# One of three off-diagonal pairs gets its transposed panel from a second layout of adj by DMA and ScalarE

**Profiler page.** The page is one execution under the profiler, slowest core; times in us unless marked ns, Lnnn a source line. Parts: engine busy times, 40 slices in busy tenths (PEclk is TensorE's granted clock), DMA queues, the critical chain, the costliest instruction groups (busy, mean ns, idle before and its releaser), DMA issues. The chain is left out here.

```text
span 2811.4 us, 38601 instructions
## 1 busy us (share of the span) xinstructions
PE 2545.4 (91%) x11485; PEld 1904.8 (68%) x11485; DVE 2455.2 (87%) x4300; ACT 1410.4 (50%) x1842; POOL 1523.1 (54%) x943
## 2 busy tenths in 40 slices
PE   3999999999999999659994799999999999999997
PEld 2666766767676777646663677777777777777775
DVE  7888888888888888968779899999999999999986
ACT  3222222223222232137774676676666667766765
POOL 1888688687868775438775113333333333333335
PEclk8999999999999999669997899999999999999998
DMA  6777677677767763125552787777677767777742
GB/s 231 263 264 266 245 266 264 247 266 255 265 249 265 256 248 106 35 66 150 138 148 80 282 333 246 263 252 255 247 261 251 254 251 253 256 258 257 260 173 60
DMA packets 203020, 631.52 MB, mean 225 GB/s; under 512 B 14737, under 2 KB 118241, under 8 KB 137313
## 3 DMA queue, kind: packets, MB, share of 16 engines
q1 hardware_dynamic: 198722, 627.96, 63.6%
q10 hardware_dynamic: 4128, 1.61, 0.3%
HBM read 620.56 MB, written 8.95 MB: 224 GB/s over the span
## 5 line engine op out<-in xcount | busy, mean ns | idle before, releaser
L1359 POOL TENSOR_TENSOR h<-h,cb 128x512 f32<-128x512 f32 x256 | 430.1, 1681 | 812.8 <-ACT h L1307 622.2
L516 POOL TENSOR_TENSOR accP<-accP,prod 128x512 f32<-128x512 f32 x450 | 765.7, 1702 | 133.7 <-DVE e_rows L540 84.3
L1370 DVE TENSOR_TENSOR lo<-raw,hi 128x1024 fp32r<-128x1024 f32 x512 | 654.5, 1311 | 55.6 <-ACT hi L1301 47.4
L1301 ACT ACTIVATE hi<-raw 128x1024 fp32r<-128x1024 f32 x512 | 536.7, 1059 | 263.1 <-PE bank L1514 245.1
L467 ACT ACTIVATE hi<-raw 128x1024 fp32r<-128x1024 f32 x272 | 287.7, 1061 | 723.6 <-PE bank L613 709.5
L548 DVE TENSOR_TENSOR lo<-raw,hi 128x1024 fp32r<-128x1024 f32 x272 | 510.2, 1915 | 0.0
L540 DVE CUSTOM_DVE_ANT_0 prod<-bank,raw 128x512 f32<-128x512 f32 x544 | 343.8, 687 | 157.6 <-POOL accP L516 89.7
L619 PE MATMUL bank<-raw,g 128*128 128x512 f32 x960 | 433.7, 594 | 0.0
L1512 PE MATMUL bank<-hi,gH 128*128 128x512 f32 x1024 | 401.7, 392 | 11.5 <-DVE lo L1370 11.4
L1514 PE MATMUL bank<-hi,gL 128*128 128x512 f32 x1024 | 399.8, 390 | 0.0
L1513 PE MATMUL bank<-lo,gH 128*128 128x512 f32 x1024 | 399.7, 390 | 0.0
(11 more groups left out here) (210 smaller groups left out, 3784.0 us busy)
## 6 DMA issues: line engine op xcount, KB each, us to landing
raw<-adj_tiles SPq DMA_DIRECT2D x512, 1024.0 KB, 4.8
cb<-c_dram SPq DMA_DIRECT2D x256, 256.0 KB, 5.3
bt<-x SPq DMA_DIRECT2D x16, 256.0 KB, 2.8
xb_dram<-xn SPq DMA_DIRECT2D x16, 256.0 KB, 2.3
nb<-xb_dram SPq DMA_DIRECT2D x16, 256.0 KB, 5.2
out<-oT SPq DMA_DIRECT2D x16, 256.0 KB, 2.5
stage<-w ACTq DMA_DIRECT2D x2, 512.0 KB, 14.9
stage<-w SPq DMA_DIRECT2D x1, 1024.0 KB, 5.5
```

Source lines behind the costliest of these rows:

```text
L516: nc.gpsimd.tensor_tensor(acc, old, prod[:, u.n % 2, m * W:(m + 1) * W], ALU.add).then_inc(acc_step, 1)
L1301: nc.scalar.activation(hi3[:, (2 * t + h) % 4, :], raw3[:, t % RING3, h * HALF:(h + 1) * HALF], ACT.Copy).then_inc(hi3_done, 1)
L1359: nc.gpsimd.tensor_tensor(h1[:, s % 4, :], h1[:, s % 4, :], cb1[:, (s // 2) % 4, :], ALU.mult).then_inc(scaled3, 1)
L1370: nc.vector.tensor_tensor(lo3[:, slot, :], raw3[:, t % RING3, h * HALF:(h + 1) * HALF], hi3[:, slot, :].bitcast(F32), ALU.subtract).then_i ...
```

**Timings so far.**

- median of three runs: 2809.89 us
- the profiled execution's own time: 2813.18 us
- its span: 2811.4 us
- TensorE busy: 2545.4 us, 91%
- VectorE busy: 2455.2 us, 87%
- GpSimd busy: 1523.1 us, 54%
- ScalarE busy: 1410.4 us, 50%
- moved by DMA: 631.52 MB, mean 225 GB/s
- 500 to 1000 us, in the first pass: busy: PE 499.56, DVE 423.11, POOL 384.07, ACT 142.22 us

**Task.**

```python
# x: 8192 x 128, adj: 8192 x 8192, float32
n0 = layernorm(x)
nbr = adj @ n0
edge = einsum('ij,ji->i', adj, adj)          # sum over j of adj[i,j] * adj[j,i]
x = x + concat(n0, nbr, edge) @ weight0 + bias0
x = x + moe_gelu(layernorm(x))               # 8 experts, top 2
d = rsqrt(sum(adj + I, axis=1))
x = x + (d * (adj + I) * d.T) @ (layernorm(x) @ weight1) + bias1
x = x + moe_relu(layernorm(x))               # 8 experts, top 2
```

**Patch.** The host hands in a second layout of `adj`, by rows. For every third pair the 1 MB tile that mirrors b is loaded from it as a third tile r of the unit, between b and a; ScalarE copies its four quarters to `PT`, where TensorE's 16 transposes put them before. The other 80 pairs and the 16 diagonal units stay as they were. The ring keeps six slots.

```diff
+    def rows_tile(row_panel, col_panel):
+        return adj_rows[bass.ds((row_panel * PANELS + col_panel) * P, P), :]
...
         for u in units:
+            u.turns, u.reads = turns, reads
             u.tile_b = len(tiles)
             tiles.append((u, "b"))
+            if not u.diag and pairs % 3 == 1:
+                u.tile_r = len(tiles)
+                tiles.append((u, "r"))
+                reads += BPP
+            else:
+                turns += BPP
             if not u.diag:
                 u.tile_a = len(tiles)
                 tiles.append((u, "a"))
...
                         old, was = tiles[t - RING1]
-                        if was == "a":
+                        if was == "r":
+                            sp.wait_ge(rows_copied, old.reads + BPP)
+                        elif was == "a":
...
-                            else:
-                                sp.wait_ge(turned, 4 * old.n + 4)
-                    src = adj_tile(u.j, u.i) if side == "b" else adj_tile(u.i, u.j)
+                            elif old.tile_r is None:
+                                sp.wait_ge(turned, old.turns + BPP)
+                    src = (adj_tile(u.j, u.i) if side == "b" else adj_tile(u.i, u.j) if side == "a"
+                           else rows_tile(u.j, u.i))
                     sp.dma_start(slot(t), src).then_inc(raw_in[t % RING1], 16)
...
+                def copy_rows(u):
+                    landed(act, u.tile_r)
+                    for m in range(BPP):
+                        act.wait_ge(product_done, 4 * u.n - 4 + m + 1)
+                        if m == 3 and copied[0]:
+                            act.wait_ge(columns_copied, copied[0])
+                        nc.scalar.activation(PT[m][:], slot(u.tile_r)[:, m * W:(m + 1) * W], ACT.Copy
+                                             ).then_inc(rows_copied, 1)
...
                 for u in units[2:]:
                     split(u)
...
+                    if u.tile_r is not None:
+                        copy_rows(u)
...
                     for m in range(BPP):
-                        v.wait_ge(turned, 4 * u.n + m + 1)
+                        if u.tile_r is None:
+                            v.wait_ge(turned, u.turns + m + 1)
+                        else:
+                            v.wait_ge(rows_copied, u.reads + m + 1)
...
                     landed(pe, u.tile_b)
-                    for m in range(BPP):
-                        turn(u, m)
+                    if u.tile_r is None:
+                        for m in range(BPP):
+                            turn(u, m)
...
+    by_rows = a["adj"].reshape(PANELS, BPP, P, PANELS, W).transpose(0, 3, 2, 1, 4)
```

More of the change, by code:

```diff
@@ L93, in newton_step, with program @@
     ch.mark(nc.vector.tensor_tensor(r, r, t, ALU.mult))
-def program(nc, x, adj_tiles, w_gnn0, bias_gnn0, router_t, w1_0, b1_0, w2_0, b2_0,
+def program(nc, x, adj_tiles, adj_rows, w_gnn0, bias_gnn0, router_t, w1_0, b1_0, w2_0, b2_0,
             w_gnn1, bias_gnn1, gate_w, gate_b, gate_bias, w1_1, b1_1, w2_1, b2_1, out):
@@ L361, in program @@
         turned = sem("turned")
+        rows_copied = sem("rows_copied")
         product_done = sem("product_done")
@@ L381, in __init__ @@
                 self.diag = i == j
-                self.tile_b = self.tile_a = self.pair = None
+                self.tile_b = self.tile_a = self.tile_r = self.pair = None
+                self.turns = self.reads = 0
         units = []
@@ L389, in program @@
         tiles = []
-        pairs = 0
+        pairs = turns = reads = 0
         for u in units:
+            u.turns, u.reads = turns, reads
             u.tile_b = len(tiles)
             tiles.append((u, "b"))
+            if not u.diag and pairs % 3 == 1:
[4 more added lines that the diff above has]
+                turns += BPP
             if not u.diag:
@@ L468, in split @@
                                              ACT.Copy).then_inc(hi_done, 1)
+                def copy_rows(u):
[6 more added lines that the diff above has]
+                                             ).then_inc(rows_copied, 1)
+                copied = [0]
                 def column_sums(g):
+                    copied[0] = g + 1
                     act.wait_ge(columns_summed, g + 1)
@@ L1599 @@
     tiles = a["adj"].reshape(PANELS, W, PANELS, BPP, P).transpose(0, 2, 4, 3, 1)
+    by_rows = a["adj"].reshape(PANELS, BPP, P, PANELS, W).transpose(0, 3, 2, 1, 4)
     laid = [
-        ("x", a["x"]), ("adj_tiles", tiles), ("w_gnn0", a["L0_gnn_weight"]), ("bias_gnn0", a["L0_gnn_bias"]),
+        ("x", a["x"]), ("adj_tiles", tiles), ("adj_rows", by_rows), ("w_gnn0", a["L0_gnn_weight"]), ("bias_gnn0", a["L0_gnn_bias"]),
         ("router_t", a["L0_ffn_router_w"].T), ("w1_0", a["L0_ffn_w1"]), ("b1_0", a["L0_ffn_b1"].T),
@@ L1612 @@
         v = _np.ascontiguousarray(v)
-        if name == "adj_tiles":
+        if name in ("adj_tiles", "adj_rows"):
             v = v.reshape(PANELS * PANELS * P, TILE)
```

**Forecast.** The prediction took TensorE to bound the first pass: 40 x 1.74 = 70 us saved at the most, about 8 given back to waits for tiles and GpSimd, so 2809.9 - 62 = 2748 us, range 2735 to 2795 us.

**Outcome.** New time over old: 0.9754, so faster.

The kernel takes 2741.01 us after the change, the median of four runs (2737.60 to 2742.63), against 2809.16 us before (four runs, 2808.26 to 2812.26): 68.15 us less, a ratio of 0.9754 with a 95% interval of 0.9737 to 0.9771. The profiled execution took 2737.60 us at a span of 2735.8 us.

The account below looks back on a forecast made before the run.

Parts of the forecast that it names:

- The main cause: First pass: taking 1.74 us of transposes out of 40 units saves TensorE 70 us at the most.
- What bounds the pass: First pass: TensorE was claimed to bound it, busy for 499.56 of 500 us at full granted clock.
- The price of 16 transposes: One unit of a pair: transposes hold TensorE for 1.74 us, from first transpose to plain matmuls, of 7.92 us.
- The ScalarE copies: Changed units: four 128x512 copies, some 0.62 us each, fit in idle ScalarE time while VectorE makes the rests.
- what is given back: First pass: small waits for tiles and GpSimd were expected to give back about 8 of the 70 us.
- The other side: Tile loads: six slots hold queues to 290 GB/s, kernel 62 us slower, 2872 us; chance of slower by over 0.2%: 0.12.

**Why the prediction was right.**

**The main cause.** The first pass goes at TensorE's pace, and the change takes 16 transposes, 1.74 us, out of 40 of its 136 units (120 pairs and 16 diagonal tiles): 40 x 1.74 = 70 us, of which 68.15 us were measured (2809.16 to 2741.01 us, ratio 0.9754, 0.9737 to 0.9771). With only the transposes removed, and neither the third tile nor its copies, the kernel took 2741.38 us; with only the third tile and its copies added it took 2804.76 us, against 2810.02 us before. In the profiled executions the first pass, from the start of the first to the start of the last split matmul, took 1044.1 us before, 971.5 after, 974.4 with the removal alone and 1043.4 with the added work alone. So the removal makes the whole gain, and the added 42 MB and 160 copies cost nothing that shows.

**What bounds the pass.** The prediction read TensorE as the bound from its busy time of 499.56 in 500 us. Busy time of pipelined matmuls alone would not prove that; with other matmuls of 1.94 us in the place of the transposes in each of the 40 units, and the products still fed by ScalarE, the kernel took 2817.08 us, 7 us more than before. TensorE's time is what the pass pays for, whoever waits. The shorter waits of VectorE before its products (132.0 to 78.8 us between 70 and 930 us) and of GpSimd before its adds (117.9 to 65.4 us) are a consequence: the same work in a shorter pass, and idle time that had cost nothing. With those other matmuls VectorE's idle time is back at 140.0 us, although none of these products waits for a transpose.

**The price of 16 transposes.** It was taken as the distance from the first transpose to the next step, 1.74 us, and that held: a unit went from 7.92 to 6.17 us. The single records would mislead. Each reads 276 ns in the kernel before:

```profile
L583 PE MATMUL bank<-ident,raw 128*128 128x128 f32 x416 | 50.6, 276 | 0.0
```

Sixteen of them one after the other would be 4.4 us, and 40 times that 177 us; pipelined they pass one per 1.74 / 16 = 0.11 us. The Trainium skill, "TensorE: Matmul & The Clock Gate", Part 4: PE-mode transpose, gives 390 ns for a 128x128 bf16 transpose in isolation and about 275 ns in one kernel's context. The records here, of float32, agree with the second (276 ns); taken as a price it would have made 40 x 16 x 0.275 = 176 us, an estimate from that page which the runs rule out.

**The ScalarE copies.** They were put at 0.62 us each, and thought to run under VectorE's rests. They took 0.60 us and came earlier: in the timeline they follow the products of the unit before, from 615.26 us, and 1.65 of their 2.37 us are over when the rests begin at 616.91. The step held all the same: between 70 and 930 us VectorE's products waited for transposes (72.0 us) and for GpSimd (6.1 us), and no wait for a copy is on record.

**The step that was mis-sized: what is given back.** The prediction let late tiles and GpSimd give back 8 of the 70 us. They gave back next to nothing in the changed kernel: 68.15 of 69.6 us came through, and between 70 and 930 us no wait of its TensorE matmuls is on record. In the profiled executions the last split matmul starts 72.6 us earlier:

```profile
L613 PE MATMUL bank<-hi,iwL x544: 388/393/628, 51.9 to 1096.0; 128*128 128x512 f32 x182
```

before, and after:

```profile
L648 PE MATMUL bank<-hi,iwL x544: 388/393/628, 51.9 to 1023.4; 128*128 128x512 f32 x182
```

That is 70 us of transposes and about 3 us more, of which the granted clock may be 2: its mean in the last 96 us of the pass was 0.98 before and 1.00 after, and 2% of 96 us are 1.9. The forecast of 2748 us was 7 us too high by this term. The fear was not idle, only early: with the change in 60 pairs TensorE did wait, 8.6 us in the same stretch, and the kernel took 2721.65 us where the transposes alone would have made it 2705.

**The other side.** The strongest way to a slower kernel was a ring of six slots that holds the queues to 290 GB/s. The changed kernel's pass moved 326 GB/s (70 to 500 us) and with 60 pairs 354. The prediction stretched 257 GB/s at a share of 0.72 to 357 at a full one; the kernel with 60 pairs came that close with the same six slots. The Trainium skill, "DMA: Bandwidth & Descriptors", Where 436 GB/s comes from, says that HBM binds transfers between HBM and SBUF at about 358 GB/s per core; the trace of the kernel with 60 pairs goes above that, 377 GB/s in one slice of 68 us. The Trainium skill, "Perfetto Trace Analysis", Roofline, says that 358 GB/s is a core's share when both cores of a pair access the memory, and that one core alone can pull more; with that the trace of this one-core program agrees.

**What to carry to other kernels.**

Where one engine is busy without a gap, price a step by the distance between starts on that engine, not by its records, and multiply. In this kernel the gain was that number as long as no other resource needed more time per period. List these needs (here, for three units, 22.0 us for TensorE, 21.5 for GpSimd, seven tiles for the queues) before moving more work: at one pair in three they fitted and the whole gain came through; at one in two 16 of 104 us were missing, 9 of them as waits of TensorE, and whether late tiles or GpSimd's adds made these was not separated. A transposed copy of an input, laid out beforehand by the host and so outside the measured time, turns TensorE's time into DMA traffic; here that was free at 326 GB/s.

**What the runs showed of the hardware that was not expected.**

One core's queues held 354 GB/s over 430 us at a share of 0.93, loading 1 MB tiles into six slots, beside four busy engines; the best slice had 377. ScalarE's copy of 128x512 float32 from SBUF took 0.60 us into PSUM and 0.63 us onto itself in SBUF (the kernel with only the added work):

```profile
L491 ACT ACTIVATE raw<-raw 128x512 f32<-128x512 f32 x136 | 81.3, 630 | 9.8 <-DVE e_rows L569 9.8
```

The extra traffic and copies did not lengthen the instructions of the other engines: GpSimd's add took 1694 ns before and 1692 after, VectorE's rest 1965 ns before, 1965 in the kernel with only the added work and 1957 after the change.
